# Halves of h made by GpSimd in the second attention, spread statistics in the first, and a stacked last feed-forward chunk

## The chip, the cores and the metric

The kernel runs on one core of one Trainium2 chip. The metric is the device time of one execution in microseconds. The core has five engines with queues of their own: TensorE (PE, its weight loads shown as PEld), VectorE (DVE), ScalarE (ACT), GpSimd (POOL) and SyncE (SP, which here only issues DMAs). Engines wait for each other by semaphores alone, which the program sets by hand.

## The reference

Eight inputs x of 256 tokens by 256 channels go through two layers of two blocks each. Every block normalizes, scales and shifts by values made from a condition c, and adds its gated result to x:

```python
mod = silu(c) @ wmod                        # per layer: sa, ca, ga, sb, cb, gb of each input
ga  = sign(ga) * max(|ga|, 0.25)            # gb likewise
x = x + ga * attention(layernorm(x) * (1 + ca) + sa)
x = x + gb * ffn(layernorm(x) * (1 + cb) + sb)
```

Layer 0 has plain softmax attention of 16 heads of 128, and a feed-forward block `down(silu(gate(h)) * up(h))` with 688 inner channels; its three weights are given as indices into a table of 16 values. Layer 1 has differential attention of 16 heads (two causal softmaxes of depth 8 a head, `A1 - lam * A2`, then a normalization by the root of the mean square within the head) and a mixture of eight experts of which two are used a token.

## The kernel before

**Stages.** The four blocks are four stages, each a loop over the 8 inputs ("batches"): first attention (16 head steps a batch), feed-forward (6 chunks of 128 inner channels), second attention (16 head steps), experts (11 chunks). A step s runs from 0 to 31, eight for each stage. Each engine has its own program with the same loops, and the order of work on an engine is the order of these programs. The fp32 operands of the large matmuls are each held as a high half and a low half (what the high half lost), and a product is three matmuls: high by high, high by low, low by high (`three`, L1375).

**From x to h and back.** For each step VectorE takes the statistics of x (`moments`: two bn_stats, two bn_aggr, an addition of eps), GpSimd raises to -1/2 (`rstd_stage`, L476), VectorE normalizes (`prep_apply`, L945), TensorE transposes (`prep`, L1389), ScalarE scales and shifts into h_f (L685), and VectorE makes h's halves (`prep_low`: a cast, L958, and a subtraction, L960), which h_ok announces. At the end of a step ScalarE gates (L698), TensorE transposes back and VectorE adds x_cur (`finish`, L973). SP then stores the sum and loads what comes next (`exchange`, L381).

**First attention.** VectorE's work of a head step: the residual of q and k (L1021), row maxima (L1029), the residual of ot (L1034), in heads 2 to 9 of batches 1 to 7 two decode instructions (L1047), the reciprocal and the normalized rows (L1052, L1054), every second head a residual of v (L1058), the residual of the transposed rows pt (L1064). GpSimd adds the decoded table entries (L521). After that work come, in head 5, `finish` of the batch before, with a copy of x_next into x_cur (L980); in head 12 all statistics of the next step from x_next; in head 13 the normalization of it. SP loads x_next two steps ahead after each finish. In batch 0 `table()` stands after head 10: it makes the table of all modulation values in 4 copies and 6 small chained instructions (L898 to L910).

**Feed-forward.** A chunk is 12 matmuls for gate and up (6 each), silu on ScalarE (L777), a product and a low half on VectorE (L1120, L1125), a high half on ScalarE (L782), and later 6 matmuls of the down projection. Gate and up of a chunk stand in the two halves of one PSUM bank. 688 is 5 chunks and 48 channels; the sixth chunk is padded to 128 with weights of zero. After the fifth chunk's place VectorE waits for the gate and up matmuls of the last chunk (gu_full), and writes the next step's h over the one that they read. GpSimd meanwhile loads and splits weights of the later stages in pieces (`job`: casts, L556, and subtractions, L557).

**Second attention.** In head 5 VectorE runs `prep_low` for the next step, and in heads 6 and 8 TensorE projects q and k from h (`narrow`), which then go through HBM to be stacked (`rows`, `stack`). GpSimd's loop for a batch has: rstd, the load of the next x, the square of the batch before (L636), its root (L639) and the scaling of y_t (L643); in the first round a table of the experts' rows is built (L645 to L652).

Of the kernel before, what the change touches and what calls it, by code (L numbers as in the profile page):

```python
# [5 lines left out]
F32 = mybir.dt.float32  # L6
F32R = mybir.dt.float32r
I32 = mybir.dt.int32
ALU = mybir.AluOpType
# [3 lines left out]
P = 128  # L13
# [23 lines left out]
FLAT_B = 2 * CC * FP + FK * C  # L37
# [23 lines left out]
def program(nc, x_in, c_t, wmod0, wmod1, wqkv0, wout0, lut_b, ffn_idx, w_c, w_vp, lam_v, gatew, w_gu, w_d, out):  # L61
    ctx = ExitStack()
    with ctx:
# [96 lines left out]
        WU = WB[:, :, CC * FP:2 * CC * FP].rearrange("p l (c n) -> p l c n", c=CC)  # L160
        WD = WB[:, :, 2 * CC * FP:FLAT_B].rearrange("p l (k n) -> p l k n", k=FK)

# [34 lines left out]
        guf = work[:, 512:1024].rearrange("p (s n) -> p s n", s=2)  # L197

# [36 lines left out]
        x_load = sem("x_load", 16, 16)  # L235
        x_store = sem("x_store", 16, 16)
# [18 lines left out]
        dcom2 = sem("dcom2")  # L255
# [108 lines left out]
        def _(sp):  # L364
# [67 lines left out]
            with sp.Fori(B, 2 * B - 2) as s:  # L432
                exchange(s, x_steps[s + B])
                stored(s)
# [29 lines left out]
        def _(pool):  # L464
# [163 lines left out]
            for b in range(B + 1):  # L628
# [35 lines left out]
        def _(act):  # L664
# [102 lines left out]
            def chunk(b, k, cur=True, prev=True, final=False):  # L767
# [6 lines left out]
                if cur:  # L774
                    act.wait_ge(gu_full, at(gu_full, b, k))
                    act.wait_ge(gu_mul, at(gu_mul, b, k - 2))
                    nc.scalar.activation(sg[:, k % 2, :], bank[k % 4][:, 0:T], ACT.Silu).then_inc(gu_silu, 1)  # L777
                n = k - 1
                if n >= 0 and cur or n < 0 and prev:
                    act.wait_ge(gu_mul, at(gu_mul, b, n))  # L780
                    act.wait_ge(down_done, at(down_done, b, last_user(n % FK, 4, FK) - (n < 0) * FK))
                    nc.scalar.activation(gu_slot(n % FK, 0), guf[:, n % 2, :], ACT.Copy).then_inc(gu_hi, 1)  # L782
# [92 lines left out]
        def _(dve):  # L875
# [18 lines left out]
            def table():  # L894

                dve.wait_ge(mod_ps, len(mods))
                src = tr_ps[:, 0:192].rearrange("p (l k b) -> p l b k", l=2, k=12)
                nc.vector.tensor_copy(mod[:, 0:B, 4:6], src[:, 0, :, 4:6])  # L898
                nc.vector.tensor_copy(mod[:, B:2 * B, :], src[:, 0, :, 6:12])
                nc.vector.tensor_copy(mod[:, 2 * B:3 * B, :], src[:, 1, :, 0:6])  # L900
                link(nc.vector.tensor_copy(mod[:, 3 * B:4 * B, :], src[:, 1, :, 6:12]))
                scale = mod[:, B:STEPS, 2:4]
                link(nc.vector.tensor_scalar(scale, scale, 1.0, None, ALU.add))
                gt = work[:, 1024:1024 + 2 * STEPS].rearrange("p (s k) -> p s k", k=2)
                ga = mod[:, 0:STEPS, 4:6]
                link(nc.vector.tensor_scalar(gt, ga, 0.0, 2.0, ALU.is_ge, ALU.mult))
                link(nc.vector.tensor_scalar(gt, gt, -1.0, None, ALU.add))
                link(nc.vector.tensor_tensor(ga, ga, gt, ALU.mult))
                link(nc.vector.tensor_scalar(ga, ga, 0.25, None, ALU.max))
                link(nc.vector.tensor_tensor(ga, ga, gt, ALU.mult))  # L910
# [9 lines left out]
            def moments(s, x):  # L920

                n = [0]

                def step_link(ins):
                    n[0] += 1
                    ins.then_inc(dcom, 1)
                    dve.wait_ge(dcom, s * 2 + n[0])

                for t in range(TT):
                    last = nc.vector.bn_stats(stats[:, t, :], x[:, t, :])  # L930
                step_link(last)
# [3 lines left out]
                step_link(last)  # L935
                nc.vector.tensor_scalar(ve[:, :], mv[:, :, 1], EPS, None, ALU.add).then_inc(var_ok, 1)  # L936

            def prep_apply(s, x, xn=xn):

                if xn is x_out:  # L940
                    dve.wait_ge(x_store, at(x_store, s - 2, 15))
                    dve.sem_inc(carrier, 1)
                dve.wait_ge(rstd_ok, at(rstd_ok, s))
# [820 lines left out]
```

## Time and profile before

| | |
|---|---|
| median of 3 runs | 1392.92 us (1391.98 to 1394.82) |
| profiled execution | 1390.95 us, span 1389.4 us |
| TensorE busy | 1287.2 us (93%) |
| VectorE busy | 1068.2 us (77%) |
| ScalarE busy | 788.3 us (57%) |
| GpSimd busy | 420.1 us (30%) |
| mean granted TensorE clock | 0.984 |

Busy shares are means over stages that are limited in different ways. A bracket at the end of a timeline line is the idle time of the engine ahead of that line and the instruction that ended it. Consecutive lines of one kind are merged, with their count (x6); the time of a merged matmul line reaches to the modelled end of its last one.

### The profile page before, as it was taken

The page shows a single profiled execution, that of the slowest core. Times are in us where ns is not written, and L with a number is a line of the kernel's source. Part 1 is how long each engine was busy: PE and PEld are TensorE (multiplying, and loading weights), DVE is VectorE, ACT ScalarE, POOL GpSimd, SP SyncE. Part 2 cuts the span into 40 slices and gives each one's busy share as a digit, 9 for nine tenths or more (in the row PEclk, how much of TensorE's full clock was granted, in tenths as well). Part 3 has the DMA queues.
Part 4 walks back from the last instruction along what each step waited for, and adds up shares of the span by engine and source line. Part 5 has one row for each costly group of instructions (what it writes and reads, how often), then busy time and mean ns, then how long its engine had stood idle before and what let it go on. Part 6 is the DMA issues. An engine that isn't in the chain of part 4 may idle for free.

```text
span 1389.4 us, 30555 instructions
## 1 busy us (share of the span) xinstructions
PE 1287.2 (93%) x10052; PEld 1226.4 (88%) x10052; DVE 1068.2 (77%) x2558; ACT 788.3 (57%) x2574; POOL 420.1 (30%) x325
## 2 busy tenths in 40 slices
PE   5999999999999999999799978889999988999997
PEld 5989999999999999999689978888888877999997
DVE  5778878798888879788655659999999974666665
ACT  4555555555555555555534459888999972333333
POOL 3433416051332506143244430333221233111211
PEclk9999999999999999999999989999999998999999
DMA  6410101000000100002232154534434400001001
GB/s 229 152 56 2 36 0 34 0 15 19 15 19 0 35 0 15 19 15 80 84 91 68 56 157 130 152 115 145 121 113 113 144 16 23 24 24 44 23 23 38
DMA packets 49324, 84.99 MB, mean 61 GB/s; under 512 B 4832, under 2 KB 23824, under 8 KB 49232
## 3 DMA queue, kind: packets, MB, share of 16 engines
q1 hardware_dynamic: 43648, 62.41, 15.0%
q0 software_dynamic: 5488, 22.01, 5.1%
q8 instruction: 24, 0.39, 0.1%
q14 instruction: 20, 0.16, 0.0%
q10 hardware_dynamic: 144, 0.02, 0.0%
HBM read 56.89 MB, written 30.15 MB: 63 GB/s over the span
## 4 chain that ended last, share of the span: by engine, by line
PE 53%; DVE 19%; ACT 12%; issue 9%; DMA 2%; POOL 2%; SPq 1%; DVEq 0%; ACTq 0%; POOLq 0%
PE bank L1375 45%; ACT pt_f L803 3%; ACT work L803 3%; PE bank L1473 3%; DVE nmax L1182 3%; ACT bank L725 2%; DVE work L1054 1%; DVE nmax L1029 1%; ACT raw L812 1%; DVE h L960 1%; DVE pt L1064 1%; DMA stack_rows<-qk 1%; DMA v<-stack_rows 1%; ACT h_f L685 1%; PE bank L1389 1%
## 5 line engine op out<-in xcount | busy, mean ns | idle before, releaser
L1375 PE MATMUL bank<-h,W 128*128 128x256 f32 x3336 | 463.5, 289 | 19.1 <-DVE h L960 16.3
L1375 PEld LDWEIGHTS bank<-h,W 128*128 128x128 f32 x3336 | 423.0, 194 | 23.5 <-issue 18.2
L521 POOL TENSOR_TENSOR raw<-raw 128x660 f32<-128x660 f32 x105 | 173.7, 1654 | 278.0 <-DVE raw L1047 274.2
L720 ACT ACTIVATE ot<-bank 128x256 fp32r<-128x256 f32 x128 | 49.3, 385 | 202.3 <-PE bank L1375 202.3
L1182 DVE TENSOR_REDUCE nmax<-bank 128x2 f32<-128x256 f32 (+1 forms) x256 | 129.4, 548 | 10.8 <-PE bank L1575 10.8
L725 ACT ACTIVATE bank<-bank,nmax 128x256 f32<-128x256 f32 x256 | 114.2, 446 | 35.6 <-DVE nmax L1029 35.0
L476 POOL TENSOR_TENSOR rstd<-ve,mhalf 128x2 f32<-128x2 f32 x33 | 23.7, 717 | 350.4 <-DVE ve L936 350.4
L1375 PE MATMUL bank<-qk 128*128 128x256 f32 x768 | 114.9, 285 | 14.2 <-DVE work L1054 14.1
L1375 PE MATMUL bank<-pt,W 128*128 128x256 f32 x816 | 119.8, 285 | 2.2 <-DVE pt L1310 1.6
L1375 PE MATMUL bank<-W,h 128*128 128x512 f32 (+1 forms) x468 | 120.9, 379 | 0.6 <-DVE W L986 0.6
L803 ACT ACTIVATE work<-bank,nmax 128x128 f32<-128x128 f32 (+1 forms) x256 | 106.8, 464 | 20.3 <-DVE nmax L1182 20.1
L1375 PE MATMUL bank<-pt,v 128*128 128x256 f32 x768 | 115.1, 286 | 2.8 <-DVE pt L1064 2.7
L1375 PEld LDWEIGHTS bank<-qk 128*128 128x128 f32 x768 | 100.9, 191 | 18.7 <-issue 18.7
L1375 PE MATMUL bank<-ot,W 128*128 128x256 f32 x768 | 114.2, 285 | 3.1 <-DVE ot L1034 3.1
L850 ACT ACTIVATE work<-bank 128x256 f32<-128x256 f32 x88 | 33.8, 384 | 144.5 <-PE bank L1375 144.5
L803 ACT ACTIVATE pt_f<-bank,nmax 128x128 f32<-128x128 f32 (+1 forms) x256 | 106.0, 454 | 9.2 <-DVE nmax L1182 9.2
L712 ACT ACTIVATE qk<-bank 128x512 fp32r<-128x512 f32 x128 | 76.7, 599 | 59.6 <-PE bank L1375 59.6
L1375 PEld LDWEIGHTS bank<-pt,W 128*128 128x128 f32 x816 | 107.1, 192 | 2.6 <-DVE pt L1310 1.8
L1375 PEld LDWEIGHTS bank<-pt,v 128*128 128x128 f32 x768 | 100.8, 191 | 6.9 <-issue 4.6
L1375 PEld LDWEIGHTS bank<-ot,W 128*128 128x128 f32 x768 | 101.1, 192 | 4.0 <-DVE ot L1034 4.0
L1021 DVE TENSOR_TENSOR qk<-bank,qk 128x512 fp32r<-128x512 f32 x128 | 87.6, 685 | 14.6 <-ACT qk L712 14.5
L1298 DVE TENSOR_TENSOR work<-work,bank 128x256 f32<-128x256 f32 x88 | 37.0, 421 | 75.7 <-ACT work L850 75.4
(184 smaller groups left out, 2789.4 us busy)
## 6 DMA issues: line engine op xcount, KB each, us to landing
stack_rows<-qk SPq DMA_DIRECT2D x64, 256.0 KB, 3.0
W<-stack_rows SPq DMA_DIRECT2D x16, 512.0 KB, 4.2
spare<-x_steps POOLq DMA_DIRECT2D x25, 256.0 KB, 3.1
raw<-wqkv SPq DMA_DIRECT2D x12, 512.0 KB, 4.9
x_steps<-xn SPq DMA_DIRECT2D x24, 256.0 KB, 2.1
x_cur<-x_steps SPq DMA_DIRECT2D x24, 256.0 KB, 2.8
v<-stack_rows SPq DMA_DIRECT2D x32, 128.0 KB, 4.4
W<-stack_rows SPq DMA_DIRECT2D x32, 128.0 KB, 4.5
```

The costliest lines, as they stand in the source:

```text
L476: nc.gpsimd.tensor_tensor(rstd[:, :], ve[:, :], mhalf[:, 0:TT], ALU.pow).then_inc(rstd_ok, 1)
L521: nc.gpsimd.tensor_tensor(decoded, decoded, entries(j), ALU.add).then_inc(pchain, 1)
L712: nc.scalar.activation(qk[:, i % 2, 0].rearrange("p m n -> p (m n)"), bank[i % 2][:, :], ACT.Copy).then_inc(qk_hi, 1)
L720: nc.scalar.activation(ot[:, n % 4, 0, :], bank[4][:, 0:T], ACT.Copy).then_inc(o_hi, 1)
L725: last = nc.scalar.activation(bank[2][:, t * T:(t + 1) * T], bank[2][:, t * T:(t + 1) * T], ACT.Exp, bias=nmax[:, n % 2, t:t + 1], accum_o ...
L803: last = nc.scalar.activation(pc(i)[:, m, t * P:t * P + keys], scores(i, t)[:, m * keys:(m + 1) * keys], ACT.Exp, bias=nmax1[:, i % 4, t, ...
L850: nc.scalar.activation(sg[:, k % 2, :], bank[k % 3][:, 0:T], ACT.Silu).then_inc(eg_silu, 1)
L1021: nc.vector.tensor_tensor(qk[:, i % 2, 1].rearrange("p m n -> p (m n)"), bank[i % 2][:, :], qk[:, i % 2, 0].rearrange("p m n -> p (m n)"). ...
L1182: last = nc.vector.tensor_reduce(nmax1[:, i % 4, t, :], scores(i, t)[:, 0:2 * keys].rearrange("p (m n) -> p m n", m=2), AX, ALU.max, negat ...
L1298: nc.vector.tensor_tensor(gated(k), sg[:, k % 2, :], bank[k % 3][:, T:2 * T], ALU.mult).then_inc(eg_up, 1)
L1375: ins = nc.tensor.matmul(ps, w(j, wp), m(j, mp), start=(first and j == 0 and a == 0), stop=(last and j == n - 1 and a == 2), **kw)
L1473: last = nc.tensor.transpose(bank[3][:, k * T + q * P:k * T + (q + 1) * P], probs[:, n % 2, q, k * P:(k + 1) * P], ident[:, :])
```

## The change

It has three parts.

In the second attention the halves of the next h are made by GpSimd, in its loop between the square and the root, instead of by VectorE in head 5.

In the first attention the copy of x_next into x_cur goes: after each finish SP loads x_cur (one step ahead) and x_next (two ahead) separately. The statistics of the next step are spread: the modulation row and the first bn_stats after head 9, the second after head 10, the aggregation after head 11, the two normalizations after heads 12 and 13. `table()` runs in four parts, after heads 10, 11, 12 and 14 of batch 0.

In the feed-forward the last chunk's 48 gate columns and 48 up columns stand in one block of 128 weight columns (gate at 0, up at 64), so one group of 6 matmuls gives both, in partitions 0 to 47 and 64 to 111 of one half bank. The instructions on ScalarE and VectorE take these partitions. The decoded weights are shorter by 256 columns, and so are the pieces that GpSimd decodes (624 instead of 660).

```diff
-FLAT_B = 2 * CC * FP + FK * C
+LAST = INTER - (FK - 1) * P
+UP_AT = 64
+FLAT_B = CC * FP + CC * (FP - P) + FK * C
...
+        def valid(k):
+
+            return slice(0, LAST if k == FK - 1 else P)
+
+        def up_ps(k):
+
+            return bank[k % 4][UP_AT:UP_AT + LAST, 0:T] if k == FK - 1 else bank[k % 4][:, T:2 * T]
...
-            def exchange(s, dst, place=x_cur, ahead_by=1):
+            def exchange(s, dst, ahead=False):
...
-                sp.dma_start(place[:, :, :], x_steps[s + ahead_by]).then_inc(x_load, 16)
+                sp.dma_start(x_cur[:, :, :], x_steps[s + 1]).then_inc(x_load, 16)
+                if ahead:
+                    sp.dma_start(x_next[:, :, :], x_steps[s + 2]).then_inc(x_ahead, 16)
...
-            with sp.Fori(0, B) as s:
-                exchange(s, x_steps[s + B], x_next, 2)
+            with sp.Fori(0, B - 1) as s:
+                exchange(s, x_steps[s + B], ahead=True)
                 stored(s)
...
                     nc.gpsimd.tensor_tensor(square[:, :, :], y_t[:, :, :], y_t[:, :, :], ALU.mult
                                             ).then_inc(d_square, 1)
+                if b < B:
+                    s = 2 * B + b + 1
+                    pool.wait_ge(h_hi, at(h_hi, s))
+                    nc.gpsimd.tensor_copy(h[:, 0], h_f[:, :, :]).then_inc(h_high, 1)
+                    pool.wait_ge(h_high, at(h_high, s))
+                    nc.gpsimd.tensor_tensor(h[:, 1], h_f[:, :, :], h[:, 0].bitcast(F32), ALU.subtract).then_inc(h_ok, 1)
+                if b:
                     pool.wait_ge(rms_in, at(rms_in, b - 1))
...
-                    nc.scalar.activation(sg[:, k % 2, :], bank[k % 4][:, 0:T], ACT.Silu).then_inc(gu_silu, 1)
+                    nc.scalar.activation(sg[valid(k), k % 2, :], bank[k % 4][valid(k), 0:T], ACT.Silu).then_inc(gu_silu, 1)
...
             def finish(s, late=False):
                 dve.wait_ge(yt_full, at(yt_full, s))
+                dve.wait_ge(x_load, at(x_load, s - 1, 15))
+                dve.sem_inc(carrier, 1)
                 if late:
-                    dve.wait_ge(x_load, at(x_load, s - 1, 15))
-                    dve.sem_inc(carrier, 1)
                     dve.wait_ge(x_store, at(x_store, s - 1, 15))
                     dve.sem_inc(carrier, 1)
-                add = nc.vector.tensor_tensor(x_out[:, :, :], x_cur[:, :, :],
-                                              tr_ps[:, :].rearrange("p (t n) -> p t n", t=TT), ALU.add)
-                if late:
-                    add.then_inc(x_moved, 1)
-                else:
-                    add.then_inc(dcom2, 1)
-                    dve.wait_ge(dcom2, at(dcom2, s))
-                    nc.vector.tensor_copy(x_cur[:, :, :], x_next[:, :, :]).then_inc(x_moved, 1)
+                nc.vector.tensor_tensor(x_out[:, :, :], x_cur[:, :, :],
+                                        tr_ps[:, :].rearrange("p (t n) -> p t n", t=TT), ALU.add).then_inc(x_moved, 1)
...
-                if cur and i == 12:
+                if cur and i == 9:
                     if prev:
-                        dve.wait_ge(x_load, at(x_load, b - 1, 15))
+                        dve.wait_ge(x_ahead, at(x_ahead, b - 1, 15))
+                        dve.sem_inc(carrier, 1)
                     else:
                         dve.wait_ge(x_second, 16)
-                    prep_stats(b + 1, x_next)
-                if cur and i == 13:
-                    prep_apply(b + 1, x_next)
+                    modulation(b + 1)
+                    moments_of(b + 1, x_next, 0)
+                if cur and i == 10:
+                    moments_of(b + 1, x_next, 1)
+                if cur and i == 11:
+                    moments_end(b + 1)
+                if cur and i in (12, 13):
+                    apply_to(b + 1, x_next, xn, i - 12)
...
-                if i == 10:
-                    table()
+                if i in (10, 11, 12, 14):
+                    table((10, 11, 12, 14).index(i))
...
-                    nc.vector.tensor_tensor(guf[:, k % 2, :], sg[:, k % 2, :], bank[k % 4][:, T:2 * T], ALU.mult
+                    nc.vector.tensor_tensor(guf[valid(k), k % 2, :], sg[valid(k), k % 2, :], up_ps(k), ALU.mult
...
-                if i == PREP_AT + 1 and cur:
-                    prep_low(b + 2 * B + 1)
...
-                    for x, w in enumerate((WG, WU)):
+                    for x, w in enumerate((WG, WU)[:2 if k < FK - 1 else 1]):
```

The new helpers `moments_of`, `moments_end` and `apply_to` are the old `moments` and `prep_apply` cut into their instructions, with the same waits in the same order.

## Rows read from the trace of the kernel before

**Rows 1.** Busy time by window (start:end, length, busy and count an engine): three batches.
```profile
224.98:304.78 79.80, 78.17 (x603) 74.03 (x602) 66.55 (x134) 43.90 (x125) 26.67 (x18) 1.00 0.05 15
726.88:742.20 15.32, 14.30 (x118) 13.86 (x118) 8.52 (x24) 6.00 (x16) 6.88 (x8) 1.00 0.29 86
991.14:1030.79 39.65, 36.66 (x302) 34.54 (x302) 36.82 (x101) 36.24 (x154) 9.12 (x5) 1.00 0.42 126
```
**Rows 2.** Timeline of TensorE (start us, us, what): first attention, feed-forward.
```profile
85.10 0.95 PE L1375 MATMUL bank<-qk 128*128 128x256 f32 x6 [1.69 <-DVE work L1054]
...
254.85 0.88 PE L1375 MATMUL bank<-ot,W 128*128 128x256 f32 x6
255.88 0.83 PE L1375 MATMUL bank<-qk 128*128 128x256 f32 x5 [0.15 <-DVE work L1054]
...
299.87 0.88 PE L1375 MATMUL bank<-ot,W 128*128 128x256 f32 x6
301.50 0.94 PE L1375 MATMUL bank<-qk 128*128 128x256 f32 x6 [0.76 <-DVE work L1054]
302.68 0.49 PE L1375 MATMUL bank<-pt,v 128*128 128x256 f32 x2 [0.24 <-DVE pt L1064]
...
738.39 1.60 PE L1375 MATMUL bank<-h,W 128*128 128x256 f32 x12
739.83 0.88 PE L1375 MATMUL bank<-pt,W 128*128 128x256 f32 x6
741.58 0.62 PE L1375 MATMUL bank<-h,W 128*128 128x256 f32 x3 [0.87 <-DVE h L960]
```
**Rows 3.** Timeline of VectorE, GpSimd and ScalarE: the copy, the statistics.
```profile
251.22 0.74 DVE L930 BATCH_NORM_STATS2 stats<-x_next 128x6 f32<-128x256 f32 x2
...
294.40 3.40 POOL L521 TENSOR_TENSOR raw<-raw 128x660 f32<-128x660 f32 x2 [1.78 <-DVE raw L1047]
...
296.65 1.43 DVE L980 COPY x_cur<-x_next 128x512 f32<-128x512 f32 x1
...
297.57 0.39 ACT L720 ACTIVATE ot<-bank 128x256 fp32r<-128x256 f32 x1 [1.64 <-PE bank L1375]
...
299.32 0.45 ACT L725 ACTIVATE bank<-bank,nmax 128x256 f32<-128x256 f32 x1 [1.36 <-DVE nmax L1029]
...
679.64 0.45 DVE L980 COPY x_cur<-x_next 128x512 f32<-128x512 f32 x1
```
**Rows 4.** Timeline of GpSimd and VectorE: the end of two feed-forward batches.
```profile
738.39 0.61 POOL L556 CAST W<-raw 128x512 fp32r<-128x512 f32 x1
...
739.08 1.35 POOL L557 TENSOR_TENSOR W<-raw,W 128x512 fp32r<-128x512 f32 x1
...
740.14 0.58 DVE L958 CAST h<-h_f 128x512 fp32r<-128x512 f32 x1 [0.86 <-PE bank L1375]
...
740.75 0.69 DVE L960 TENSOR_TENSOR h<-h_f,h 128x512 fp32r<-128x512 f32 x1
...
786.50 0.43 DVE L958 CAST h<-h_f 128x512 fp32r<-128x512 f32 x1
```
**Rows 5.** The chain of waits (start us, us, what): second attention, a middle and the last batch.
```profile
991.14 1.80 ACT work L803 x8
...
996.15 0.60 ACT qk L764
...
1110.79 0.69 DVE h L960
```
**Rows 6.** Timeline of the engines: heads 4 to 6 of a second-attention batch.
```profile
988.08 1.03 POOL L636 TENSOR_TENSOR spare<-y_t 128x512 f32<-128x512 f32 x1 [2.15 <-DVE y_t L1164]
...
988.17 0.95 DVE L1196 SCALAR_TENSOR_TENSOR ratio<-den,nlam,rden 128x4 f32<-128x4 f32 x1
...
990.24 1.09 ACT L685 ACTIVATE h_f<-bank,mod_now 128x256 f32<-128x256 f32 x2
...
994.35 0.84 PE L1375 MATMUL bank<-h,W 128*128 128x256 f32 x5
```

More of the change, by code:

```diff
@@ L427, in stack @@
                                  q_rows[half, 32 * i:32 * i + 32]).then_inc(stack_in[half], 16)
[L429 to L430 removed]
+            with sp.Fori(0, B - 1) as s:
+                exchange(s, x_steps[s + B], ahead=True)
                 stored(s)
[L432 removed]
+            with sp.Fori(B - 1, 2 * B - 2) as s:
                 exchange(s, x_steps[s + B])
@@ L781, in chunk @@
                     act.wait_ge(down_done, at(down_done, b, last_user(n % FK, 4, FK) - (n < 0) * FK))
-                    nc.scalar.activation(gu_slot(n % FK, 0), guf[:, n % 2, :], ACT.Copy).then_inc(gu_hi, 1)
+                    rows = valid(n % FK)
+                    nc.scalar.activation(gu_slot(n % FK, 0)[rows], guf[rows, n % 2, :], ACT.Copy).then_inc(gu_hi, 1)
             for k in range(FK):
@@ L892, in shifts, with table @@
                 link(nc.vector.tensor_scalar(mod[:, 0:B, 2:4], mod[:, 0:B, 2:4], 1.0, None, ALU.add))
[L894 to L901, printed above, removed]
+            def table(part):
                 scale = mod[:, B:STEPS, 2:4]
-                link(nc.vector.tensor_scalar(scale, scale, 1.0, None, ALU.add))
                 gt = work[:, 1024:1024 + 2 * STEPS].rearrange("p (s k) -> p s k", k=2)
                 ga = mod[:, 0:STEPS, 4:6]
[L906 to L910, printed above, removed]
+                if part == 0:
+                    dve.wait_ge(mod_ps, len(mods))
+                    src = tr_ps[:, 0:192].rearrange("p (l k b) -> p l b k", l=2, k=12)
+                    nc.vector.tensor_copy(mod[:, 0:B, 4:6], src[:, 0, :, 4:6])
+                    nc.vector.tensor_copy(mod[:, B:2 * B, :], src[:, 0, :, 6:12])
+                    nc.vector.tensor_copy(mod[:, 2 * B:3 * B, :], src[:, 1, :, 0:6])
+                    link(nc.vector.tensor_copy(mod[:, 3 * B:4 * B, :], src[:, 1, :, 6:12]))
+                if part == 1:
+                    link(nc.vector.tensor_scalar(scale, scale, 1.0, None, ALU.add))
+                    link(nc.vector.tensor_scalar(gt, ga, 0.0, 2.0, ALU.is_ge, ALU.mult))
+                if part == 2:
+                    link(nc.vector.tensor_scalar(gt, gt, -1.0, None, ALU.add))
+                    link(nc.vector.tensor_tensor(ga, ga, gt, ALU.mult))
+                if part == 3:
+                    link(nc.vector.tensor_scalar(ga, ga, 0.25, None, ALU.max))
+                    link(nc.vector.tensor_tensor(ga, ga, gt, ALU.mult))
             def modulation(s):
@@ L920, in moments, with moments_of, moments_end @@
             def moments(s, x):
-                n = [0]
-                def step_link(ins):
-                    n[0] += 1
+                for t in range(TT):
+                    moments_of(s, x, t)
+                moments_end(s)
+            def moments_of(s, x, t):
+                ins = nc.vector.bn_stats(stats[:, t, :], x[:, t, :])
+                if t == TT - 1:
                     ins.then_inc(dcom, 1)
[L927 to L931, printed above, removed]
+            def moments_end(s):
+                dve.wait_ge(dcom, s * 2 + 1)
                 dve.sem_inc(carrier, 1)
@@ L1124, in chunk @@
                     dve.wait_ge(gu_hi, at(gu_hi, b, n))
-                    nc.vector.tensor_tensor(gu_slot(n % FK, 1), guf[:, n % 2, :],
-                                            gu_slot(n % FK, 0).bitcast(F32), ALU.subtract).then_inc(gu_lo, 1)
+                    rows = valid(n % FK)
+                    nc.vector.tensor_tensor(gu_slot(n % FK, 1)[rows], guf[rows, n % 2, :],
+                                            gu_slot(n % FK, 0)[rows].bitcast(F32), ALU.subtract).then_inc(gu_lo, 1)
                 if k == 0 and prev:
```

32 lines of the change are left out of this document (19 added, 13 removed).

## The prediction

> **What bounds the kernel now.** I read the view by windows first: one batch of each stage that the change touches, and which engine fills it. In the first attention a batch of 79.80 us has TensorE busy for 78.17; VectorE has 13 us free. In the feed-forward a batch of 15.32 us has 14.30 of TensorE, and VectorE and ScalarE are half idle. In the second attention three engines run side by side: in 39.65 us TensorE 36.66, VectorE 36.82, ScalarE 36.24 [rows 1]. So in the first two stages only what makes TensorE wait counts, and in the third the chain of waits decides which engine is late where. Second I read TensorE's timeline for its bracketed waits, third the timelines of the engines that they name, last the chain of waits in the second attention.
>
> The bracket understates a TensorE wait, since the modelled end of a matmul lies past its issue slot. Twelve matmuls of 256 columns start 1.44 us ahead of the next line (738.39 to 739.83), 0.12 each; so I take lost time as the distance of starts less 0.12 a matmul [rows 2].
>
> **First attention: the copy goes.** In head 5 the batch before is finished: VectorE adds, then copies x_next into x_cur. The copy starts at 296.65 and takes 1.43 us; with GpSimd idle the same copy took 0.45 at 679.64. It ends 0.28 after GpSimd's two decode additions (294.40 + 3.40 = 297.80): it stood still while they ran [rows 3]. Behind it stand the residual and the row maxima of the next head, then ScalarE's exponentials, which idled 1.36 us until 299.32, then the normalized rows, for which TensorE waits: 299.87 + 0.72 = 300.59 against 301.50, 0.91 lost; and 301.50 + 0.72 = 302.22 against 302.68, 0.46 more [rows 2, 3]. Without the copy VectorE goes on at 296.65. From the copy's end (298.08) to the exponentials 1.24 us passed, so they could start at 297.89; ScalarE is busy with ot until 297.57 + 0.39 = 297.96 [rows 3]. So the maxima are no longer late, and all behind them comes 1.36 us sooner, more than the 0.91; of the 0.46 I leave 0.1, as the head still has the addition, the decodes and a v residual. That is 0.91 + 0.36 = 1.27, in 7 batches (1 to 7; the eighth finish falls outside the loop): 8.9 us. Upper bound 1.37 x 7 = 9.6. Lower bound 0: the wait is only handed to what follows the addition. What is new is a wait of the addition on x_cur's load, issued a batch earlier (some 80 us), and a second load that SP issues behind the store, in time for head 9, three heads of 79.80 / 16 us, about 15 us, on; SP has nothing else here. The cover is wide for both.
>
> **Statistics spread.** Now they stand in one block after head 12 (the two bn_stats alone 0.74 at 251.22), and TensorE loses 254.85 + 0.72 = 255.57 to 255.88, 0.31 [rows 2, 3]. Afterwards the pieces are 0.1 to 0.5 us behind heads 9 to 13, each smaller than the addition that head 5 bears above, so the 0.31 goes: 7 x 0.31 = 2.2 us. The heads 9 and 10 still have decodes about them, so the lower end is a loss of the same size, -2.2. The statistics' end moves one head forward, the normalized rows stay at head 13, and the wait for h at the batch's end stays.
>
> **The table in four parts** (batch 0, once): behind it TensorE idles 1.69 us at 85.10 [rows 2]. Parts of well under the statistics' block should leave 0.5 of it, since head 11 now also has the end of the statistics: 1.2 us; bounds 0 and 1.7. The decode's shorter rows (660 to 624 columns) I count at nothing: GpSimd's additions are hidden behind TensorE, and without that cover they would be worth 5% of 3.40 us a head [rows 3].
>
> **Feed-forward: six matmuls fewer a batch.** 6 x 0.12 = 0.72 us, 5.8 over 8 batches, if TensorE alone set the pace. It does not at the end of a batch: the next batch's first chunk waits for h (0.87 at 741.58) [rows 2]. VectorE makes h from the moment that the last chunk's matmuls are done: a cast and a subtraction (0.69). The cast at 740.14 took 0.58, against 0.43 at 786.50, and ended at 740.72, 0.29 after GpSimd's weight subtraction (739.08 + 1.35 = 740.43) [rows 4]: the same standstill as the copy's. With the up part gone, the cast is asked for 0.72 sooner, at 739.42, 0.34 after GpSimd has begun. It then again ends at about 740.71, h at 741.41, the next batch starts as before. GpSimd's start hangs on the normalized rows of the same batch, so it does not move against the batch's start. So nothing in batches 0 to 5 that I can see; in batch 6 VectorE itself is late, and batch 7 hides its last chunk behind the row exchange. Bounds 0 and 5.8; I take 0.3, which is half of a 512-column subtraction (0.69) in the last weight piece, now 256 columns wide, before the stage starts.
>
> **Second attention: h's halves move to GpSimd.** VectorE is rid of 0.43 + 0.69 = 1.12 us a batch. It isn't late there: the chain of waits runs from ScalarE's exponentials (991.14) over TensorE to ScalarE's qk copy (996.15), past VectorE's halves [rows 5]. So the six middle batches gain nothing. In the last batch the chain does go through them (1110.79) [rows 5], and in the first, where GpSimd builds a table beside them, they take longer; I put 1.0 us on both together. Below: GpSimd needs 0.61 for a cast and 1.35 for the subtraction [rows 4]; h_f is done at 990.24 + 1.09 = 991.33, so h at about 993.5, and TensorE's projection that needs it starts at 994.35 [rows 6]. The slack is 0.8 us. Queued behind on GpSimd are the root of the mean square and the scaling of y_t, which wait for a later VectorE reduction anyhow. In the first batch the table, ahead of the halves till now, comes behind them; its instructions then meet other VectorE ones. Bounds: +9.0 (1.12 x 8) and -15.7, 0.61 + 1.35 = 1.96 a batch, if all of GpSimd's time lands on the path.
> That VectorE gives its time wholly to others is not sure either: at 988.17 its small ratio took 0.95 and ended with GpSimd's square (988.08 + 1.03) [rows 6]. The Trainium skill (SBUF — State Buffer, Who interferes with whom) says that a VectorE instruction with two inputs in SBUF contends with a GpSimd instruction that reads SBUF, and that the later one fully blocks. The trace agrees with that 0.95. By that rule the next head's ratio would wait for GpSimd's subtraction and most of the 1.12 us would be lost again, which leaves the sum as it is.
>
> **Sum.** 8.9 + 2.2 + 1.2 + 0.3 + 1.0 = 13.6 us. The profiled execution took 1390.95 (span 1389.4, 1.55 around it), so 1377.4. The runs shown lie higher (1391.98 to 1394.82, median 1392.92, 1.97 above it); against that median I predict 1379.3.
>
> **Rivals.**
> 1. The feed-forward pays: GpSimd's pieces fall elsewhere and h comes 0.72 sooner. For: the wait of 0.87 shows TensorE ahead. Against: the cast's end is tied to GpSimd's in every middle batch. 5.5 more, 1373.8.
> 2. The second attention pays all of the 1.12: VectorE has only 2.8 of 39.65 us free. Against: the chain passes it by. 8.0 more, 1371.3.
> 3. The copy's wait stays under another name: the addition and the decodes keep head 6 late. For: VectorE has little spare in a decode head. Against: ScalarE's 297.96. 8.9 less, 1388.2.
> 4. Slower: GpSimd becomes the bound of the second attention. Place: TensorE's projection after head 6, and VectorE's ratio beside it. Price: 1.96 us in each of 8 batches, 15.7, and the 1.0 lost: 1396.0. It decides from the point where h comes more than 0.8 us later than I have it. For: ratio and square at 988. Against: GpSimd is idle from 989.11 to then.
> That the change doesn't do what it says is rival 3.
>
> **Numbers.** My forecast has 0.60, its own range 1374 to 1384. Rivals 1 and 2 have 0.10 each, 3 has 0.12, 4 has 0.05, the rest 0.03. The range that holds 8 in 10 goes from 1370 (rival 2 just inside) to 1388. About 0.2%, 2.8 us, is what can be told from no change: faster means under 1390.1. Forecast, rivals 1 and 2 and most of 3 make that 0.90; same 0.06, slower 0.04.
>
> **What would show it.** Right: a batch of the first attention at 78.2 us, without the waits of 0.76 and 0.15 behind the normalized rows; the batch-0 wait under 0.7; a feed-forward batch still at 15.3, TensorE's wait for h grown to about 1.6, and VectorE's cast near 1.3 us; a second-attention batch at 39.6 with GpSimd's subtraction done before TensorE's projection. Wrong: a feed-forward batch of 14.6; a second-attention batch that moved by over 0.3; TensorE waiting for GpSimd's h; a first-attention batch still above 79.

## The result and the profile after

The changed kernel takes 1376.53 us (median of 4 runs, 1375.94 to 1378.34) against 1393.05 for the kernel before (4 runs, 1391.98 to 1394.82). The ratio is 0.9882, with a 95% interval of 0.9865 to 0.9899: 14 to 19 us less. The forecast was 1379.3, 2.8 us above. The profiled execution took 1376.67 us, its span is 1375.1: 14.3 below the span before.

The lines have new numbers: the matmuls' L1375 is now L1408, the halves of h L958 and L960 are L992 and L994, GpSimd's decode additions L521 are L533, its weight pieces L556 and L557 are L568 and L569, and its new halves of h are L653 and L655.

Busy time by window in the changed kernel, for the same three batches as in [rows 1] (columns as there):

```profile
225.00:303.13 78.13, 77.67 (x602) 73.94 (x601) 65.14 (x133) 43.80 (x126) 25.40 (x19) 1.00 0.06 18
727.30:742.58 15.28, 13.83 (x111) 13.19 (x111) 9.31 (x25) 6.00 (x16) 6.85 (x9) 1.00 0.30 86
977.31:1016.96 39.65, 36.65 (x302) 34.54 (x302) 36.04 (x99) 36.04 (x153) 11.23 (x7) 1.00 0.42 126
```

A batch of the first attention is 1.67 us shorter, of the feed-forward 0.04, of the second attention not at all. In the feed-forward TensorE has 0.47 us less to do by its modelled ends, and the batch keeps its length. In the second attention VectorE has 0.8 us less and GpSimd 2.1 more.

The timeline of the changed kernel in heads 5 and 6 of a first-attention batch, against [rows 2, 3]:

```profile
288.45 3.23 POOL L533 TENSOR_TENSOR raw<-raw 128x624 f32<-128x624 f32 x2 [1.95 <-DVE raw L1075]
...
289.98 0.68 DVE L1007 TENSOR_TENSOR xn<-x_cur,bank 128x512 f32<-128x512 f32 x1
290.57 0.68 DVE L1049 TENSOR_TENSOR qk<-bank,qk 128x512 fp32r<-128x512 f32 x1
291.17 0.68 DVE L1057 TENSOR_REDUCE nmax<-bank 128x2 f32<-128x512 f32 x1
...
291.93 0.45 ACT L744 ACTIVATE bank<-bank,nmax 128x256 f32<-128x256 f32 x1
...
293.94 0.88 PE L1408 MATMUL bank<-ot,W 128*128 128x256 f32 x6
294.66 0.88 PE L1408 MATMUL bank<-qk 128*128 128x256 f32 x6
295.52 0.97 PE L1408 MATMUL bank<-pt,v 128*128 128x256 f32 x6
```

Behind the addition at 289.98 the qk residual follows at once. The exponentials at 291.93 carry no bracket, where there was one of 1.36. TensorE goes from ot to qk 0.72 later, the six matmuls' own time (0.91 more before), and then loses 0.14 (0.46 before).

The place behind the table in batch 0, before and after:

```profile
81.81 1.60 PE L1375 MATMUL bank<-h,W 128*128 128x256 f32 x12
```

```profile
80.82 1.60 PE L1408 MATMUL bank<-h,W 128*128 128x256 f32 x12
82.54 0.95 PE L1408 MATMUL bank<-qk 128*128 128x256 f32 x6
```

By the distance of starts TensorE loses 82.54 - 80.82 - 1.44 = 0.28 there; before it was 85.10 - 81.81 - 1.44 = 1.85 [rows 2].

The feed-forward, end of a batch:

```profile
739.40 0.61 POOL L568 CAST W<-raw 128x512 fp32r<-128x512 f32 x1
739.41 0.88 PE L1408 MATMUL bank<-h,W 128*128 128x256 f32 x6
739.65 0.65 DVE L1160 TENSOR_TENSOR pt<-work,pt 128x256 fp32r<-128x256 f32 x1
740.10 1.34 POOL L569 TENSOR_TENSOR W<-raw,W 128x512 fp32r<-128x512 f32 x1
...
740.35 0.97 PE L1408 MATMUL bank<-pt,W 128*128 128x256 f32 x6
...
740.44 1.28 DVE L992 CAST h<-h_f 128x512 fp32r<-128x512 f32 x1
741.75 0.69 DVE L994 TENSOR_TENSOR h<-h_f,h 128x512 fp32r<-128x512 f32 x1
...
742.58 1.69 PE L1408 MATMUL bank<-h,W 128*128 128x256 f32 x12 [1.25 <-DVE h L994]
```

The cast takes 1.28 (0.58 in [rows 4]) and ends at 741.72, 0.28 after GpSimd (740.10 + 1.34 = 741.44). TensorE's wait for h by the distance of starts is 742.58 - 740.35 - 0.72 = 1.51. The forecast's 1.6 was the bracket of 0.87 and 0.72 more; by the distance of starts the wait before was 741.58 - 739.83 - 0.72 = 1.03 [rows 2], so it grew by 0.48 only. The rest of the six matmuls' 0.72 is lost one step earlier: TensorE starts the down projection at 740.35, 740.35 - 739.41 - 0.72 = 0.22 late, behind VectorE's low half of the chunk before. That low half takes 0.65 at 739.65 (0.42 in other chunks) and ends 0.29 after GpSimd's cast (739.40 + 0.61): a second standstill, which the forecast did not name (before, the low half took 0.66 at 738.62, and nothing waited for it).

The second attention, where h now comes from GpSimd:

```profile
934.23 1.03 POOL L648 TENSOR_TENSOR spare<-y_t 128x512 f32<-128x512 f32 x1 [2.13 <-DVE y_t L1199]
934.32 0.96 DVE L1231 SCALAR_TENSOR_TENSOR ratio<-den,nlam,rden 128x4 f32<-128x4 f32 x1
...
937.54 0.61 POOL L653 CAST h<-h_f 128x512 fp32r<-128x512 f32 x1 [2.29 <-ACT h_f L704]
938.24 1.27 POOL L655 TENSOR_TENSOR h<-h_f,h 128x512 fp32r<-128x512 f32 x1
...
939.34 0.22 DVE L1231 SCALAR_TENSOR_TENSOR ratio<-den,nlam,rden 128x4 f32<-128x4 f32 x1
939.60 0.75 DVE L1237 SCALAR_TENSOR_TENSOR work<-work,ratio 128x128 f32<-128x128 f32 x2
...
940.50 1.68 PE L1408 MATMUL bank<-h,W 128*128 128x256 f32 x12
941.35 5.46 POOL L658 TENSOR_TENSOR ssum<-ssum,mhalf 128x32 f32<-128x32 f32 x1 [1.85 <-DVE ssum L1209]
...
944.76 0.22 DVE L1231 SCALAR_TENSOR_TENSOR ratio<-den,nlam,rden 128x4 f32<-128x4 f32 x1
```

GpSimd is done at 939.51, and TensorE's projection starts 0.99 later without a wait. VectorE's next ratio starts 0.17 before that end and takes 0.22 (as most of its rows do), and the weighted difference starts 0.09 after it.

The 14.3 us of the two profiled executions, by anchors that both traces have (VectorE's first cast of h in a batch, the second qk residual of the row exchange, the first row maxima of the second attention): up to the first h 2.5 (the waits behind the table 1.6, the rest earlier in the start-up loads); seven first-attention batches 11.7; feed-forward 0.1; row exchange between the stages -1.6; second attention 1.5; the last stage 0.

### The profile page after: what moved, and what is told of

It is laid out like the page before. It is cut to its first block, busy times and chain, and to the rows that moved or that the text cites. A ratio compares the mean times of both kernels' runs of the same rounds, so it can differ in the third digit from the quotient of the medians.

```text
span 1375.1 us, 30504 instructions
## 1 busy us (share of the span) xinstructions
PE 1282.9 (93%) x10004; PEld 1222.8 (89%) x10004; DVE 1050.5 (76%) x2534; ACT 785.8 (57%) x2574; POOL 428.1 (31%) x341
## 4 chain that ended last, share of the span: by engine, by line
PE 65%; DVE 13%; ACT 12%; issue 6%; POOL 2%; DMA 1%; SPq 0%; DVEq 0%; ACTq 0%; POOLq 0%
PE bank L1408 55%; PE bank L1506 4%; ACT pt_f L823 4%; ACT work L823 4%; DVE nmax L1217 3%; ACT raw L832 1%; DVE h L994 1%; ACT h_f L704 1%; PE bank L1422 1%; DVE h L992 1%; PE bank L1399 1%; PE bank L1622 1%; DVE pt_f L1237 1%; DVE spare L978 1%; DVE work L1237 1%
## 5 line engine op out<-in xcount | busy, mean ns | idle before, releaser
L1408 PE MATMUL bank<-h,W 128*128 128x256 f32 x3288 | 459.4, 290 | 21.2 <-DVE h L994 18.3
L1408 PEld LDWEIGHTS bank<-h,W 128*128 128x128 f32 x3288 | 418.6, 194 | 26.2 <-issue 21.1
L533 POOL TENSOR_TENSOR raw<-raw 128x624 f32<-128x624 f32 x105 | 164.8, 1569 | 317.8 <-DVE raw L1075 314.0
L1408 PE MATMUL bank<-pt,W 128*128 128x256 f32 x816 | 120.5, 286 | 2.4 <-DVE pt L1343 1.6
L1408 PE MATMUL bank<-W,h 128*128 128x512 f32 (+1 forms) x468 | 121.0, 380 | 0.6 <-DVE W L1014 0.6
L744 ACT ACTIVATE bank<-bank,nmax 128x256 f32<-128x256 f32 x256 | 114.4, 447 | 12.3 <-DVE nmax L1057 11.8
L1408 PE MATMUL bank<-qk 128*128 128x256 f32 x768 | 113.8, 284 | 4.2 <-DVE work L1082 3.9
L1408 PE MATMUL bank<-ot,W 128*128 128x256 f32 x768 | 114.3, 285 | 3.0 <-DVE ot L1062 3.0
L1408 PE MATMUL bank<-pt,v 128*128 128x256 f32 x768 | 115.3, 286 | 1.0 <-DVE pt L1092 1.0
L1408 PEld LDWEIGHTS bank<-pt,W 128*128 128x128 f32 x816 | 106.8, 192 | 4.2 <-DVE pt L1160 2.2
L1408 PEld LDWEIGHTS bank<-qk 128*128 128x128 f32 x768 | 101.4, 192 | 6.1 <-issue 6.1
L1408 PEld LDWEIGHTS bank<-pt,v 128*128 128x128 f32 x768 | 100.9, 191 | 4.8 <-issue 2.5
L1408 PEld LDWEIGHTS bank<-ot,W 128*128 128x128 f32 x768 | 101.1, 192 | 4.0 <-DVE ot L1062 4.0
L1049 DVE TENSOR_TENSOR qk<-bank,qk 128x512 fp32r<-128x512 f32 x128 | 87.6, 684 | 14.9 <-ACT qk L731 13.8
```

Of the source, the lines that this page charges most:

```text
L533: nc.gpsimd.tensor_tensor(decoded, decoded, entries(j), ALU.add).then_inc(pchain, 1)
L744: last = nc.scalar.activation(bank[2][:, t * T:(t + 1) * T], bank[2][:, t * T:(t + 1) * T], ACT.Exp, bias=nmax[:, n % 2, t:t + 1], accum_o ...
L1049: nc.vector.tensor_tensor(qk[:, i % 2, 1].rearrange("p m n -> p (m n)"), bank[i % 2][:, :], qk[:, i % 2, 0].rearrange("p m n -> p (m n)"). ...
L1408: ins = nc.tensor.matmul(ps, w(j, wp), m(j, mp), start=(first and j == 0 and a == 0), stop=(last and j == n - 1 and a == 2), **kw)
```

## The experiments

Eleven kernels, each timed in five rounds beside the kernel before (its median lay between 1391.58 and 1393.05). The theory is the forecast's: the first attention brings nearly all, VectorE's standstill behind GpSimd hides the six matmuls of the feed-forward, and the second attention gains at its ends alone. The rivals are those numbered in the prediction. A batch's length is the distance between two of VectorE's casts of h, in the middle of the stage.

| kernel | median us | ratio to before | first-attention batch | feed-forward batch |
|---|---|---|---|---|
| before | 1393.05 | 1 | 79.80 | 15.31 |
| changed | 1376.53 | 0.9882 (0.9865 to 0.9899) | 78.13 | 15.28 |
| e1 first attention's part alone | 1379.46 | 0.9912 (0.9895 to 0.9928) | 78.23 | 15.30 |
| e2 copy's removal alone | 1383.13 | 0.9943 (0.9924 to 0.9963) | 78.60 | 15.31 |
| e3 stacked chunk alone | 1390.23 | 0.9985 (0.9975 to 0.9995) | 79.50 | 15.30 |
| e4 GpSimd's halves alone | 1391.69 | 0.9992 (0.998 to 1.0005) | 79.80 | 15.30 |
| e5 changed, weights first | 1377.85 | 0.9901 (0.9885 to 0.9917) | 78.13 | 15.77 |
| e6 before, weights first | 1398.21 | 1.0049 (1.0034 to 1.0065) | 79.81 | 16.50 |
| e7 changed, subtraction twice | 1385.42 | 0.9951 (0.9936 to 0.9965) | 78.13 | 15.28 |
| e8 changed, table early | 1376.39 | 0.9887 (0.987 to 0.9904) | 78.12 | 15.28 |
| e9 changed, weights parted | 1370.59 | 0.9847 (0.9832 to 0.9862) | 78.12 | 14.43 |
| e10 before, weights parted | 1392.05 | 0.9996 (0.9985 to 1.0007) | 79.81 | 15.16 |
| e11 e9 with e8's table | 1369.58 | 0.9837 (0.9824 to 0.9851) | 78.11 | 14.43 |

**The parts one by one, e1 to e4.** Each is the kernel before with some of the change's edits. e1 has those of the exchange, finish, the statistics and the table:

```
-                add.then_inc(dcom2, 1)
-                nc.vector.tensor_copy(x_cur[:, :, :], x_next[:, :, :]).then_inc(x_moved, 1)
+                sp.dma_start(x_next[:, :, :], x_steps[s + 2]).then_inc(x_ahead, 16)
...
+                if cur and i in (12, 13):
+                    apply_to(b + 1, x_next, xn, i - 12)
...
+                if i in (10, 11, 12, 14):
+                    table((10, 11, 12, 14).index(i))
```

> The kernel before with the first attention's part alone: no copy in finish, the second load behind the first, statistics in pieces, the table in four. My sum gives 8.9 + 2.2 + 1.2 = 12.3 us less than before; from the two traces (six batches of 79.80 against 78.13 us) I expect 12 to 13.5, so nearly all of the change's gain. Rival 3 (the copy's wait stays under another name): 3.4 us less. Rivals 1 and 2 (feed-forward or second attention pay) need this part to be at most 9 us.

Measured: 0.0088 of 1393, 12.3 us less (10.0 to 14.6). That is about three quarters of the changed kernel's gain; rival 3 (3.4) is out, and so are rivals 1 and 2, which needed this part at 9 us or less.

e2 is e1 with statistics and table as before:

```
-                if cur and i == 9:
+                if cur and i == 12:
...
-                if cur and i == 10:
                     moments_of(b + 1, x_next, 1)
-                if cur and i == 11:
                     moments_end(b + 1)
-                if cur and i in (12, 13):
-                    apply_to(b + 1, x_next, xn, i - 12)
+                if cur and i == 13:
+                    prep_apply(b + 1, x_next)
...
-                if i in (10, 11, 12, 14):
-                    table((10, 11, 12, 14).index(i))
+                if i == 10:
+                    for part in range(4):
+                        table(part)
```

> As the run above, but with the statistics in one block after head 12 and the table in one piece, as before: the copy's removal and its new loads alone. My term is 8.9 us less than before (1.27 in 7 batches), and the waits of TensorE after the statistics (0.31 a batch) and after the table (1.69 once) should be there again. If the statistics were the larger part, or the standstill of the copy were not what made head 6 late, it is 3 to 5 us less (the copy's own 0.45 in 7 batches is 3.2).

Measured: 7.9 us less (5.2 to 10.6). The trace gives it more sharply. By windows one batch of e2, then (second fence) of e1:

```profile
182.65:261.25 78.60, 77.97 (x600) 73.99 (x601) 65.22 (x133) 43.83 (x124) 26.68 (x18) 1.00 0.06 19
```

```profile
181.22:259.45 78.23, 77.74 (x600) 73.93 (x601) 65.42 (x133) 43.71 (x124) 26.69 (x18) 1.00 0.06 19
```

79.80 - 78.60 = 1.20 a batch is the copy, 78.60 - 78.23 = 0.37 the spread statistics. The wait behind the table is there again in e2's timeline of TensorE:

```profile
85.35 0.95 PE L1390 MATMUL bank<-qk 128*128 128x256 f32 x6 [1.46 <-DVE work L1064]
```

e3 takes the stacked chunk alone:

```
+LAST = INTER - (FK - 1) * P
+UP_AT = 64
...
-                    for x, w in enumerate((WG, WU)):
+                    for x, w in enumerate((WG, WU)[:2 if k < FK - 1 else 1]):
```

> The kernel before with only the last feed-forward chunk stacked (six matmuls fewer a batch). Theory, VectorE's cast of h stands still until GpSimd's second weight subtraction ends: a batch still 15.3 us, the cast near 1.3 us, TensorE's wait for h near 1.6 by the distance of starts, in all 0 to 0.5 us less than before. Rival 1 (TensorE sets the pace): a batch of 14.6, 5.8 us less.

Measured: 2.1 us less (0.7 to 3.5), more than expected, but not in the feed-forward, whose batch is 15.30. The first-attention batch is 79.50, 0.30 shorter, 2.1 in seven. The timeline of e3 shows why:

```profile
294.79 3.22 POOL L531 TENSOR_TENSOR raw<-raw 128x624 f32<-128x624 f32 x2 [1.96 <-DVE raw L1058]
...
297.02 1.27 DVE L991 COPY x_cur<-x_next 128x512 f32<-128x512 f32 x1
...
738.94 1.29 DVE L969 CAST h<-h_f 128x512 fp32r<-128x512 f32 x1
```

The decode's additions take 3.22 in place of 3.40 (624 columns in place of 660). The copy ends 0.28 after them (297.02 + 1.27 = 298.29 against 298.01), as in [rows 3], so it comes free sooner. TensorE's loss behind it falls from 0.91 to 0.68 (301.67 - 300.27 - 0.72 in e3), 0.23 of the 0.30. The cast at 738.94 stands still as forecast.

e4 takes GpSimd's halves alone:

```
+                    nc.gpsimd.tensor_copy(h[:, 0], h_f[:, :, :]).then_inc(h_high, 1)
+                    pool.wait_ge(h_high, at(h_high, s))
+                    nc.gpsimd.tensor_tensor(h[:, 1], h_f[:, :, :], h[:, 0].bitcast(F32), ALU.subtract).then_inc(h_ok, 1)
...
-                if i == PREP_AT + 1 and cur:
-                    prep_low(b + 2 * B + 1)
```

> The kernel before with only the second attention's halves of h on GpSimd. Theory: a batch still 39.65 us, the first and the last batch together 1.0 us faster, in all 0.5 to 1.5 us less than before. Rival 2 (VectorE is the bound, all its 1.12 us counts): 9.0 us less. Rival 4 (GpSimd becomes the bound): 3 us more or worse.

Measured: 1.1 us less, with an interval that holds none (-0.7 to 2.8). By the trace the second attention, from its first row maxima to the next stage's first cast of h, takes 365.16 us against 366.92 before: 1.8. Traces of kernels with the same second attention spread, but the two groups stay apart: 366.26 to 368.02 in the six traces without GpSimd's halves, 365.11 to 365.40 in the four that have them and no other edit there. Rivals 2 and 4 are out.

**What hides the six matmuls, e5, e6, e9 and e10.** First GpSimd's weight pieces were moved ahead of the next input's load and of the clearing, once in the changed kernel and once in the kernel before:

```
-                if b < B - 1:
-                    next_input(b + 1)
...
-                link(nc.gpsimd.memset(zeros[b].bitcast(F32), 0.0))
-                job(b)
+                if b < B - 2:
+                    job(b)
+                    next_input(b + 1)
...
+                link(nc.gpsimd.memset(zeros[b].bitcast(F32), 0.0))
```

> The changed kernel, with GpSimd's order in the feed-forward's batches 0 to 5 turned round: the weight pieces directly behind the reciprocal roots, then the next input's load, then the clearing of 1024 columns (batches 6 and 7: clearing behind the pieces). The pieces' subtractions are then over about 1.5 us before VectorE is asked for the cast of h. If VectorE's standstill hides the six matmuls: the cast takes 0.43 instead of 1.28, h comes about 1.0 us sooner, a batch of 14.3 us in place of 15.28, 5 to 6 us less than the changed kernel in six batches. If something else sets the batch (the chunk before, ScalarE, the next chunk's waits): the cast gets short and the batch stays above 15, under 1 us less. If the standstill is only moved to the gated products of an earlier chunk: 1 to 3 us less.

> The same order of GpSimd's work in the kernel before, with its six matmuls more. There VectorE is asked for the cast only 0.15 us before GpSimd is done, so the theory gives 0.15 in six batches, 0.5 to 1.2 us less than before, a batch of 15.15. Together with the run above this prices the six matmuls themselves: if the order alone were worth 5 us here too, the matmuls would be worth nothing.

Both missed: e5 is 1.3 us slower than the changed kernel by medians (the intervals overlap; a batch of its trace is 0.49 longer), e6 6.6 slower than before. The timeline of e5 names the mistake:

```profile
736.56 2.02 DVE L982 TENSOR_SCALAR spare<-spare,mv,rstd 128x256 f32<-128x256 f32 x2
737.17 1.26 POOL L569 TENSOR_TENSOR W<-raw,W 128x512 fp32r<-128x512 f32 x1
...
738.64 0.66 PE L1426 MATMUL bank<-ident,spare 128*128 128x128 f32 x4 [1.48 <-DVE spare L982]
...
742.71 0.97 POOL L621 MEMSET W<- 128x1024 f32 x1
...
742.96 0.42 DVE L1164 TENSOR_TENSOR pt<-work,pt 128x256 fp32r<-128x256 f32 x1
743.75 0.43 DVE L996 CAST h<-h_f 128x512 fp32r<-128x512 f32 x1 [0.37 <-PE bank L1412]
```

The cast is free (0.43), but now the normalized rows take 2.02 in place of 0.73 and TensorE's transposes wait 1.48 for them: the standstill was handed on, inside the same batch, to an instruction that is needed sooner. The pair still prices the six matmuls where no cast stands still: 16.50 - 15.77 = 0.73 a batch.

So the pieces were parted, one between the normalized rows and the cast, one behind h, the clearing between them:

```
+                    if at_ and between:
+                        between()
...
+                def between(b=b):
+                    link(nc.gpsimd.memset(zeros[b].bitcast(F32), 0.0))
+                    if b < B - 2:
+                        pool.wait_ge(h_ok, at(h_ok, B + b + 1))
...
-                link(nc.gpsimd.memset(zeros[b].bitcast(F32), 0.0))
-                job(b)
+                job(b, between)
```

> The changed kernel with the weight pieces of batches 0 to 5 parted: first half directly behind the next input's load (two us earlier than its second half came before), then the clearing, then a wait until VectorE has made h, then the second half. Neither the normalized rows nor the cast of h should then meet a subtraction of GpSimd's. If the standstill is what hides the six matmuls: cast 0.43, a batch of 14.3 to 14.5 us in place of 15.28, 4.5 to 6 us less than the changed kernel, which would beat both kernels. If there is always another VectorE instruction that pays for a subtraction (the gated products of the next batch's first chunks): batch above 15, under 2 us less.

> The same parted pieces in the kernel before, with its six matmuls more a batch. The cast of h loses only its 0.15 of standstill: batch 15.15, 0.5 to 1.5 us less than before. The distance to the run above is then the price of the six matmuls without the standstill, 0.72 a batch by their own time, 4 to 5 us in six batches beside the first attention's gain.

Both batches came as the theory said. Timeline of e9:

```profile
735.00 1.28 POOL L571 TENSOR_TENSOR W<-raw,W 128x512 fp32r<-128x512 f32 x1
736.34 0.95 POOL L620 MEMSET W<- 128x1024 f32 x1
...
738.40 0.43 DVE L999 CAST h<-h_f 128x512 fp32r<-128x512 f32 x1 [0.38 <-PE bank L1415]
738.86 0.69 DVE L1001 TENSOR_TENSOR h<-h_f,h 128x512 fp32r<-128x512 f32 x1
739.58 0.42 DVE L1161 TENSOR_TENSOR work<-work,bank 48x256 f32<-48x256 f32 x1
...
739.68 1.13 POOL L570 CAST W<-raw 128x512 fp32r<-128x512 f32 x1 [2.40 <-DVE h L1001]
739.68 1.69 PE L1415 MATMUL bank<-h,W 128*128 128x256 f32 x12 [0.63 <-DVE h L1001]
739.93 0.41 DVE L1167 TENSOR_TENSOR pt<-work,pt 128x256 fp32r<-128x256 f32 x1
```

and of e10:

```profile
722.75 0.43 DVE L965 CAST h<-h_f 128x512 fp32r<-128x512 f32 x1 [1.10 <-PE bank L1382]
...
724.04 1.70 PE L1382 MATMUL bank<-h,W 128*128 128x256 f32 x12 [0.72 <-DVE h L967]
```

The cast takes 0.43 in both (in e9 the stage's first one still takes 1.08). With the six matmuls a batch is 15.16, without them 14.43: 0.73, their own time. The order of GpSimd's work alone is worth 0.6 us (-1.0 to 2.1), the six matmuls alone nothing in the feed-forward (e3), both together 15.31 - 14.43 = 0.88 a batch. e9 is 5.9 us below the changed kernel by medians, 4.9 by their ratios to before, whose intervals don't meet; in the traces the stretch from the last first-attention h to the row exchange's second qk residual is 4.4 us shorter (134.01 against 138.37), and part of the rest is the row exchange behind it (14.50 against 16.66), which this edit does not touch.

**How much room GpSimd has in the second attention, e7.** The changed kernel with the subtraction done a second time:

```
-                    nc.gpsimd.tensor_tensor(h[:, 1], h_f[:, :, :], h[:, 0].bitcast(F32), ALU.subtract).then_inc(h_ok, 1)
+                    nc.gpsimd.tensor_tensor(h[:, 1], h_f[:, :, :], h[:, 0].bitcast(F32), ALU.subtract).then_inc(h_twice, 1)
+                    pool.wait_ge(h_twice, b + 1)
+                    nc.gpsimd.tensor_tensor(h[:, 1], h_f[:, :, :], h[:, 0].bitcast(F32), ALU.subtract).then_inc(h_ok, 1)
```

> The changed kernel with GpSimd's subtraction in the second attention done twice, so that h comes 1.35 us later. In the trace h is ready at 898.23 and the projection that needs it starts at 899.23, so 1.0 us is free: 0.35 a batch falls on TensorE's projection, behind which ScalarE's qk copy idles already, 2 to 4 us in 7 batches, and more (up to 1.3 a batch, 10 us) if VectorE's reduction stands still meanwhile. If GpSimd's path is covered far more widely than that: no difference.

Measured: 8.9 us above the changed kernel by medians; in the trace the second attention takes 372.67 against 365.40, 7.3 in eight batches. That lies between the two sizes. Timeline of e7, then its chain of waits:

```profile
944.74 1.27 POOL L658 TENSOR_TENSOR h<-h_f,h 128x512 fp32r<-128x512 f32 x1
944.75 1.80 DVE L1240 SCALAR_TENSOR_TENSOR work<-work,ratio 128x128 f32<-128x128 f32 x2
...
946.07 1.70 PE L1411 MATMUL bank<-h,W 128*128 128x256 f32 x12 [0.17 <-POOL h L658]
```

```profile
944.74 1.28 POOL h L658
946.07 1.71 PE bank L1411 x12
947.88 0.60 ACT qk L786
```

TensorE's bracket is 0.17, and a bracket understates the wait. Counted from GpSimd's square of the same batch, the projection starts 6.69 us in (946.07 - 939.38), against 6.27 in the changed kernel (940.50 - 934.23): 0.42 later, and so in six batches of the trace alike. ScalarE's qk copy behind it comes as much later, and the chain of waits runs from GpSimd's second subtraction through the projection into that copy; in the changed kernel it passes GpSimd's halves by. VectorE pays too: its weighted difference meets the second subtraction and takes 1.80 in place of 0.75 (in the changed kernel it comes 0.09 after GpSimd is done, 939.60 against 939.51), and the row maxima behind it come 1.05 later. A batch in the middle of the stage, between two of GpSimd's squares, is 0.52 longer (40.17 against 39.65), the first ones more. By the chain, then, 0.42 of the 0.52 is the late projection. VectorE's row maxima end only 0.05 before the qk copy does (948.43 and 948.48); what VectorE's standstill alone would cost, and what it adds in the first batches, is not shown.

**The table, e8, and both together, e11.** The table of the second attention was built at the end of the feed-forward (e8 on the changed kernel, e11 on e9):

```
             pool.sem_inc(zero_ok, 1)
+            link(nc.gpsimd.memset(flat[:, 0:EI], 0.0))
+            for lo in (0, 32):
...
-                if b == 0:
-                    link(nc.gpsimd.memset(flat[:, 0:EI], 0.0))
-                    for lo in (0, 32):
```

> The changed kernel with the selection table of the second attention built at the end of the feed-forward (GpSimd waits there 14 us for the row exchange) in place of behind h in the first batch. In the first batch VectorE's weighted difference at 825.22 took 2.76 us in place of 0.75, up to the end of the selections; that goes: 1 to 2 us less than the changed kernel, unless the copies that the exchange needs meet the table's instructions instead (no difference, or 1 us more).

> The parted pieces and the early selection table together on the changed kernel. By the trace of the early table its first second-attention batch was 79.11 over two batches in place of 80.09, 1.0 us less, so 1 us below the parted pieces alone, 5.5 to 7 us below the changed kernel, if the two don't touch; no further gain if the table's 1.0 was the exchange's spread between runs.

In time both are unclear: e8 0.1 us below the changed kernel and e11 1.0 below e9, with intervals that overlap widely. In the traces the second attention is 1.7 us shorter in e8 (363.65 against 365.40) and 0.8 in e11 (364.28 against 365.11). That is the expected size or near it, and both lie below the 365.11 to 365.40 of the four traces with the same halves and the table late; but the six traces without the halves on GpSimd differ among themselves by as much (366.26 to 368.02), and these are single traces. e11 has the lowest median of all, 1369.58; that its table adds to e9's gain is not shown.

## Why the prediction was right, and where it was not

**The copy**, 1.27 in 7 batches, 8.9: e2 measured 1.20, 8.4. The exponentials start without a wait, as worked out from [rows 3]; what is left of the second wait is 0.14, where I left 0.1.

**The statistics**, 0.31 in 7, 2.2: e1 against e2 measured 0.37, 2.6. TensorE's wait is gone, and no new one came in heads 9 to 13.

**The decode's shorter rows**, counted at nothing: this step failed in its reason. I held the additions to be hidden behind TensorE; but the copy stood still until their end, and I had worked that out myself for the copy's own term. With the copy in place they pay 0.30 a batch (e3), 2.1 in all; with the copy gone 0.10 is left (78.23 to 78.13), 0.7. The error is small because the other edit removed what it would have paid through.

**The table**, 1.2: the two traces show 1.6 (1.85 lost before, 0.28 after). Over all runs TensorE's first h comes at 102.16 to 106.60 us with the table in one piece (six traces, mean 104.1) and at 101.28 to 103.26 in four (seven, mean 102.3).

**The feed-forward**, 0.3, with the six matmuls hidden: from the last first-attention h to the row exchange's second qk residual the changed kernel has 138.37 against 138.46, e3 138.99, and e1, without the stack, 139.18. Nothing that stands out of that spread. The cast's 1.28 and the end 0.28 behind GpSimd are those foretold; the wait for h grew by 0.48, not by 0.72, because VectorE's low half of the chunk before stands still as well and takes 0.22. e9 with e10 shows the cause: take the standstills away and the same six matmuls are worth 0.73 a batch. Rival 1 named the right price and the right condition, and the condition did not hold.

**The second attention**, 1.0 at its two ends: 1.5 by the two traces, 1.8 in e4, and 39.65 in a middle batch as before. The first batch has 1.0 of it (from the first row maxima to GpSimd's first square 51.01 before, 49.98 in the changed kernel, 49.92 in e4). The last end, which I had in the same 1.0, is not shown: between the last two squares it is 38.03, 37.59 and 38.09. GpSimd's slack was 0.99, where I had 0.8. The next head's ratio, which I feared would wait for the subtraction, took its 0.22. Rival 4's condition did not hold, but its mechanism is real: with h 1.35 later e7 pays 0.52 in a middle batch and 0.9 on the average of eight, and it pays at the place that the rival named, TensorE's projection. The 0.99 before TensorE is still not all the room there is to watch: VectorE's weighted difference comes only 0.09 behind the subtraction, and stands still when the subtraction ends later.

**Not in the sum:** the row exchange between the stages took 1.6 longer in the profiled execution (16.66 against 15.05). It is not the change: over all thirteen traces it takes 14.3 to 17.3, e1, which leaves that part alone, 16.63, and e9, which has the whole change, 14.50. It ends in TensorE's wait for the loaded rows of v. Start-up gave 1.0 back.

So the sum of 13.6 met 14.3 between the profiled executions, with errors of 0.2 to 0.7 in six terms, four of them too low, and two spreads that nearly cancel. That the two agree so closely is in part luck: the six terms alone come to 14.9. The medians lie 16.5 apart; of the 2.8 us between forecast and result the terms and the two spreads explain 0.7. The rest is not explained; it is no more than four executions of one kernel spread (2.4 and 2.8 us).

## What to carry to other kernels

Work taken off TensorE is worth nothing while the instruction that it waits for is held up elsewhere; ask what the wait's producer ends with, not when it is asked for. Where VectorE stands still behind GpSimd, look for every instruction that can meet a GpSimd subtraction before moving it: moved as a block it held up the next producer, parted around both it made a batch 0.85 shorter. And an edit counted at nothing because it is hidden must be checked against each wait in which its instruction is named as the end.

## What the runs showed of the hardware

Whether VectorE stands still depends on which instruction GpSimd runs, not on how long that takes. GpSimd's clearing of 128 x 1024 (0.97 us at 742.71 in e5) held nothing up: VectorE's low half at 742.96 beside it, a subtraction of two tiles, took its usual 0.42. The root over 128 x 32 takes GpSimd 5.46 us (941.35 in the changed kernel, to 946.81), and the ratio of VectorE at 944.76, inside it, took 0.22, while beside the square of 128 x 512 the same ratio took 0.96 and ended with it.
The Trainium skill (SBUF — State Buffer, Who interferes with whom) says that a VectorE instruction with two inputs in SBUF contends with a GpSimd instruction that reads SBUF, and not with one that only writes. The rows of the clearing and of the square agree with it (0.42, 0.96); the root reads SBUF too and its row does not (0.22). Why, no run here shows.

The standstill works in both directions: in e9 GpSimd's cast at 739.68, which usually takes 0.61, took 1.13 beside VectorE's product at 739.58 and low half at 739.93, which took their usual 0.42 and 0.41. It is a single row; that these held it up is inferred from the time alone.
